# A decoder layer: order of the first transfers, the first norm's root, and self values inside the key projection

## The diff under test

- The transfers start with the first batch's rows, then chunks 0 to 2 and the self biases, then the second batch's rows; the cross biases and masks follow.
- GpSimd's first root and first bias addition come ahead of the clearings of the cross key stacks (`set_ones`); the mask conversions move behind the second batch's norm on VectorE.
- The key projection reads weight columns 32 to 159 in place of 0 to 127: three copies of the keys and the values, in partitions 96 to 127. `v_project S` is gone; the last key block is copied from partitions 0 to 31; the blocks' zeros are written once, ahead of time.
- The transposes that keep TensorE busy are 26 ahead of the first turn (28) and 6 behind it (14).

```diff
-WARM_UP = 28
+WARM_UP = 26
+WARM_AFTER_TURN = 6
...
+        self.v_rows = slice(P - self.VD, P)
+        self.k_rows_used = P - head_dim if causal else P
...
 SYNC_ORDER = """
-load_chunk 0-1, load_x 0, load_biases C, load_chunk 2, load_biases S, load_x 1, load_chunk 3, load_pad 0, load_chunk 4, stack_k S0,
+load_x 0, load_chunk 0-2, load_biases S, load_x 1, load_biases C, load_chunk 3, load_pad 0, load_chunk 4, stack_k S0,
...
 POOL_ORDER = """
-set_ones 0-1, root S0, bias_residual S0.0, root S1, split_low 3, bias_residual S0.1, bias_residual S1.0-1, query_mask 0-1, split_low 4-9,
+root S0, bias_residual S0.0, set_ones 0, root S1, set_ones 1, split_low 3, bias_residual S0.1, bias_residual S1.0-1, query_mask 0-1, split_low 4-9,
...
 SCALAR_ORDER = """
-turned_high S0.0, split_high 0, turned_high S0.1, split_high 1-2, k_high S0, v_bias S0, q_high S0.0, split_high 3, q_high S0.1,
+split_high 0, turned_high S0.0-1, split_high 1-2, k_high S0, v_bias S0, q_high S0.0, split_high 3, q_high S0.1,
...
 VECTOR_ORDER = """
-norm_stats S0, norm_apply S0, turned_low S0.0, set_idents, split_low 0, turned_low S0.1, set_masks, split_low 1-2, k_low S0, k_spread S0,
-v_for_use S0, norm_stats S1, norm_apply S1, q_low S0.0, max_scan S0.0-1, q_low S0.1, max_scan S0.2-4, turned_low S1.0-1, max_scan S0.5-6,
+set_idents, clear_blocks 0, norm_stats S0, clear_blocks 1, norm_apply S0, split_low 0, turned_low S0.0-1, split_low 1-2, k_low S0, k_spread S0, v_for_use S0,
+norm_stats S1, q_low S0.0, norm_apply S1, set_masks, max_scan S0.0-1, q_low S0.1, max_scan S0.2-4, turned_low S1.0-1, max_scan S0.5-6,
...
 TENSOR_ORDER = """
-turn S0.0-1, k_project S0, v_project S0, v_turn S0, q_project S0.0-1, max_unit S0.0-1, turn S1.0, max_unit S0.2-4, turn S1.1,
-max_unit S0.5-6, k_project S1, max_unit S0.7-8, v_project S1, shift_turn S0.0, max_unit S0.9-10, v_turn S1, max_unit S0.11, q_project S1.0,
+turn S0.0-1, k_project S0, v_turn S0, q_project S0.0-1, max_unit S0.0-1, turn S1.0, max_unit S0.2-4, turn S1.1,
+max_unit S0.5-6, k_project S1, max_unit S0.7-8, shift_turn S0.0, max_unit S0.9-10, v_turn S1, max_unit S0.11, q_project S1.0,
...
             def v_bias(A, m):
...
-                act.wait_ge(A.v_ready, m + 1)
-                act.activation(A.v_new[:, :], proj[1][0:A.VD, 0:S], ACT.Identity, bias=A.bv[:, 0:1]).then_inc(A.v_done, 1)
+                if A.causal:
+                    act.wait_ge(A.k_ready, m + 1)
+                else:
+                    act.wait_ge(A.v_ready, m + 1)
+                values = proj[0 if A.causal else 1][A.v_rows, 0:S]
+                act.activation(A.v_new[A.v_rows, :], values, ACT.Identity, bias=A.bv[A.v_rows, 0:1]).then_inc(A.v_done, 1)
...
+            def clear_blocks(m):
+
+                dve.memset(SELF.k_blocks[m][SELF.k_rows_used:P, 0:SELF.NB - 1, :].bitcast(F32), 0.0).then_inc(blocks_zero, 1)
+                dve.memset(SELF.k_blocks[m][0:SELF.k_rows_used, SELF.NB - 1, :].bitcast(F32), 0.0).then_inc(blocks_zero, 1)
...
-                for g in range(A.NB):
-                    dve.tensor_scalar(A.k_blocks[m][:, g, :], A.k_parts[0][:, :].bitcast(F32), A.block_mask[:, g:g + 1], None, ALU.mult).then_inc(A.kb_ready, 1)
+                rows = slice(0, A.k_rows_used)
+                for g in range(A.NB - 1):
+                    dve.tensor_scalar(A.k_blocks[m][rows, g, :], A.k_parts[0][rows, :].bitcast(F32), A.block_mask[rows, g:g + 1], None, ALU.mult).then_inc(A.kb_ready, 1)
+                dve.tensor_copy(A.k_blocks[m][A.k_rows_used:P, A.NB - 1, :], A.k_parts[0][0:A.HD, :].bitcast(F32)).then_inc(A.kb_ready, 1)
...
-                    keep_warm(WARM_UP // 2)
+                    keep_warm(WARM_AFTER_TURN)
...
+                cols = slice(A.VD, A.VD + P) if A.causal else slice(0, P)
...
-                        pe.matmul(proj[0][:, 0:S], A.wkv[part][:, k, 0:P], xt[m][0][:, k, :], start=part == 0 and k == 0, stop=False)
+                        pe.matmul(proj[0][:, 0:S], A.wkv[part][:, k, cols], xt[m][0][:, k, :], start=part == 0 and k == 0, stop=False)
...
                 freed["proj0"] = (A.k_lo, m + 1)
+                if A.causal:
+                    freed["values"] = (A.v_done, m + 1)
```

More of the change, by code:

```diff
@@ L229, in build @@
             A.bk = sb(es, f"{A.name}_bk", [P, 1], F32)
-            A.bv = sb(es, f"{A.name}_bv", [A.VD, 1], F32)
+            A.bv = sb(es, f"{A.name}_bv", [P, 1], F32)
             A.bo = sb(es, f"{A.name}_bo", [P, D], F32)
@@ L233, in build @@
             A.k_parts = [sb(es, f"{A.name}_k{n}", [P, S], F32R) for n in range(2)]
-            A.v_new = sb(es, f"{A.name}_v_new", [A.VD, S], F32)
+            A.v_new = sb(es, f"{A.name}_v_new", [P, S], F32)
             A.v_use = [sb(es, f"{A.name}_v_use{m}", [P, NT, A.KB, 32], F32) for m in range(B)]
@@ L306, in build @@
         pad_loaded, padf_set, mask_q_ready = [sem(f"pad_loaded{m}") for m in range(B)], sem("padf_set"), sem("mask_q_ready")
-        divided = sem("divided")
+        divided, blocks_zero = sem("divided"), sem("blocks_zero")
         for A in (SELF, CROSS):
@@ L410, in load_biases @@
                 sp.dma_start(A.bk[:, :], A.w["bk"]).then_inc(biases_in, 16)
-                sp.dma_start(A.bv[:, :], A.w["bv"]).then_inc(biases_in, 16)
+                sp.dma_start(A.bv[A.v_rows, :], A.w["bv"]).then_inc(biases_in, 16)
                 sp.dma_start(A.bo[:, :], A.w["bo"].partition_broadcast(P)).then_inc(biases_in, 16)
@@ L617, in k_high @@
                         act.wait_ge(k_spilled[m - 1], 16 * 2)
-                act.activation(A.k_parts[0][:, :], proj[0][:, 0:S], ACT.Identity, bias=A.bk[:, 0:1]).then_inc(A.k_hi, 1)
+                rows = slice(0, A.k_rows_used)
+                act.activation(A.k_parts[0][rows, :], proj[0][rows, 0:S], ACT.Identity, bias=A.bk[rows, 0:1]).then_inc(A.k_hi, 1)
             def v_bias(A, m):
@@ L751, in k_low @@
                 dve.wait_ge(A.k_hi, m + 1)
-                dve.scalar_tensor_tensor(out=A.k_parts[1][:, :], in0=proj[0][:, 0:S], scalar=A.bk[:, 0:1],
-                                         in1=A.k_parts[0][:, :].bitcast(F32), op0=ALU.add, op1=ALU.subtract).then_inc(A.k_lo, 1)
+                rows = slice(0, A.k_rows_used)
+                dve.scalar_tensor_tensor(out=A.k_parts[1][rows, :], in0=proj[0][rows, 0:S], scalar=A.bk[rows, 0:1],
+                                         in1=A.k_parts[0][rows, :].bitcast(F32), op0=ALU.add, op1=ALU.subtract).then_inc(A.k_lo, 1)
             def k_spread(A, m):
@@ L758, in k_spread @@
                     dve.wait_ge(ident_set, 8)
+                dve.wait_ge(blocks_zero, 2 * (m + 1))
                 dve.wait_ge(A.k_hi, m + 1)
-                for g in range(A.NB):
-                    dve.tensor_scalar(A.k_blocks[m][:, g, :], A.k_parts[0][:, :].bitcast(F32), A.block_mask[:, g:g + 1], None, ALU.mult).then_inc(A.kb_ready, 1)
+                rows = slice(0, A.k_rows_used)
+                for g in range(A.NB - 1):
+                    dve.tensor_scalar(A.k_blocks[m][rows, g, :], A.k_parts[0][rows, :].bitcast(F32), A.block_mask[rows, g:g + 1], None, ALU.mult).then_inc(A.kb_ready, 1)
+                dve.tensor_copy(A.k_blocks[m][A.k_rows_used:P, A.NB - 1, :], A.k_parts[0][0:A.HD, :].bitcast(F32)).then_inc(A.kb_ready, 1)
             def v_for_use(A, m):
@@ L866, in hidden @@
                 dve.tensor_copy(hid[:, n % RING, cols], h16[:, n % 2, cols]).then_inc(hid_ready, 1)
-            do = dict(split_low=split_low, set_idents=set_idents, set_masks=set_masks, norm_stats=norm_stats, norm_apply=norm_apply, ffn_stats=ffn_stats, ffn_norm=ffn_norm, turned_low=turned_low,
+            do = dict(split_low=split_low, clear_blocks=clear_blocks, set_idents=set_idents, set_masks=set_masks, norm_stats=norm_stats, norm_apply=norm_apply, ffn_stats=ffn_stats, ffn_norm=ffn_norm, turned_low=turned_low,
                       q_low=q_low, k_low=k_low, k_spread=k_spread, v_for_use=v_for_use, max_scan=max_scan,
@@ L891, in wait_free @@
                     pe.wait_ge(*freed[name])
+                if name == "proj0" and "values" in freed:
+                    pe.wait_ge(*freed.pop("values"))
             def three(out, a, b, first, last):
@@ L925, in k_project @@
                 pe.wait_ge(*((A.xt_hi, NT * (m + 1)) if A.causal else (split_hi, ctx_chunk[m] + 1)))
+                cols = slice(A.VD, A.VD + P) if A.causal else slice(0, P)
                 for part in range(2):
                     for k in range(DC):
-                        pe.matmul(proj[0][:, 0:S], A.wkv[part][:, k, 0:P], xt[m][0][:, k, :], start=part == 0 and k == 0, stop=False)
+                        pe.matmul(proj[0][:, 0:S], A.wkv[part][:, k, cols], xt[m][0][:, k, :], start=part == 0 and k == 0, stop=False)
                 projected_ready(A, m, A.wkv_chunk)
                 for k in range(DC):
-                    mm = pe.matmul(proj[0][:, 0:S], A.wkv[0][:, k, 0:P], xt[m][1][:, k, :], start=False, stop=k == DC - 1)
```

(9 more changed lines are left out.)

## The computation

```
x = x + self_attention(layernorm(x))          # 16 heads of 32, ONE key head and ONE value head (32 columns each), causal
x = x + cross_attention(layernorm(x), ctx)    # 32 heads of 16, 8 key groups, masks
x = x + ffn(layernorm(x))                     # 512 -> 2048 -> 512, gelu, float16 in and out
```

## The kernel as it stood

| | before |
|---|---|
| time, median of 3 runs (lowest to highest) | 263.62 us (263.49 to 264.48) |
| span of the profiled execution, slowest core | 259.2 us (cores: 255.0 to 259.2 us) |
| TensorE busy | 236.4 us, 91% |
| VectorE busy | 160.2 us, 62% |
| ScalarE busy | 118.7 us, 46% |
| GpSimd busy | 117.7 us, 45% |
| mean granted TensorE clock of the slowest core | 0.976 |

### One profiled run, no edit

One profiled execution on the slowest core, in us unless ns is written; L12 is line 12 of the kernel. 1 busy time (PEld: TensorE's weight loads), 2 busy tenths in 40 slices (PEclk: granted clock), 3 DMA queues, 4 the chain that ended last, 5 costly groups with the idle time before them and its releaser, 6 DMA issues.

```text
span 259.2 us, 4004 instructions; the slowest of 8 cores (255.0 to 259.2 us)
## 1 busy us (share of the span) xinstructions
PE 236.4 (91%) x1346; PEld 162.7 (63%) x1346; DVE 160.2 (62%) x540; ACT 118.7 (46%) x198; POOL 117.7 (45%) x94
## 2 busy tenths in 40 slices
PE   6289999799889989899999999899989999999992
PEld 6288679343657644565934444454569888988881
DVE  2278793855656797899199989538137462333325
ACT  1052443447242530276456658769954442616200
POOL 8921848233649633052950012685353760424203
PEclk9869999979999999999999999999999999999998
DMA  6970085976267575391207774523451342050004
GB/s 159 260 225 18 21 226 147 256 228 149 95 210 155 112 176 71 79 135 18 86 8 194 88 155 50 162 91 92 151 149 52 94 114 81 3 162 0 3 0 162
DMA packets 26100, 30.03 MB, mean 116 GB/s; under 512 B 3544, under 2 KB 15448, under 8 KB 26072
## 3 DMA queue, kind: packets, MB, share of 16 engines
q1 hardware_dynamic: 26080, 29.78, 45.8%
HBM read 23.71 MB, written 5.87 MB: 114 GB/s over the span
## 4 chain that ended last, share of the span: by engine, by line
PE 60%; DVE 20%; issue 8%; POOL 5%; DMA 3%; SPq 2%; ACT 1%; DVEq 0%; POOLq 0%; ACTq 0%
PE proj L896 16%; PE up L1059 10%; PE down L1075 10%; DVE max L793 7%; PE score L1001 4%; DVE cross_row_max L793 4%; PE heads_ps L1026 4%; PE max L973 3%; PE score L1004 3%; PE sums_ps L1026 3%; DMA self_q_stack<-self_q_rows 2%; PE proj L908 2%; POOL cross_k_stack L511 1%; POOL cross_k_stack L509 1%; PE proj L928 1%
## 5 line engine op out<-in xcount | busy, mean ns | idle before, releaser
L793 DVE CUSTOM_DVE_ANT_0 max<-max,mask_q 128x256 f32<-128x256 f32 x128 | 49.9, 456 | 2.2 <-issue 2.1
L643 ACT ACTIVATE probs<-score,padc_f 128x512 f32<-128x512 f32 x56 | 37.3, 691 | 16.7 <-PE score L1004 14.6
L866 DVE CAST hid<-h 128x256 fp32r<-128x256 f16 (+1 forms) x28 | 18.3, 666 | 28.8 <-ACT h L670 17.0
L1059 PE MATMUL up<-xf,w0r 128*128 128x256 f32 (+1 forms) x224 | 32.1, 299 | 1.1 <-ACT h L670 1.1
L538 POOL TENSOR_TENSOR w0r<-stage,w0r 128x1024 fp32r<-128x1024 f32 x8 | 19.5, 2440 | 29.1 <-ACT w0r L589 29.1
L1059 PEld LDWEIGHTS up<-xf,w0r 128*128 128x128 f32 x224 | 29.8, 190 | 3.9 <-issue 2.1
L973 PE MATMUL max<-cross_k_blocks,q 128*128 128x512 f32 x64 | 29.5, 485 | 2.0 <-DVE cross_row_max L793 1.5
L1075 PE MATMUL down<-w1r,hid 128*128 128x512 f32 x128 | 31.1, 393 | 0.0
L670 ACT ACTIVATE h<-up,bias 128x256 f16<-128x256 f32 (+1 forms) x28 | 13.8, 502 | 29.8 <-PE up L1059 22.7
L1075 PEld LDWEIGHTS down<-w1r,hid 128*128 128x128 f32 x128 | 23.5, 188 | 5.1 <-DVE hid L866 0.5
L538 POOL TENSOR_TENSOR w1r<-stage,w1r 128x1024 fp32r<-128x1024 f32 x8 | 19.2, 2406 | 16.4 <-ACT w1r L589 16.4
(11 more groups left out here) (142 smaller groups left out, 385.8 us busy)
## 6 DMA issues: line engine op xcount, KB each, us to landing
stage<-in_w SPq DMA_DIRECT2D x16, 512.0 KB, 4.2
self_q_stack<-self_q_rows SPq DMA_DIRECT2D x12, 256.0 KB, 5.6
cross_q_stack<-cross_q_rows SPq DMA_DIRECT2D x12, 256.0 KB, 6.2
self_q_rows<-q SPq DMA_DIRECT2D x8, 256.0 KB, 3.6
cross_q_rows<-q SPq DMA_DIRECT2D x8, 256.0 KB, 3.0
probs<-in_self_wq SPq DMA_DIRECT2D x2, 512.0 KB, 5.8
x_keep<-in_x SPq DMA_DIRECT2D x4, 256.0 KB, 6.7
stage<-in_ctx_t SPq DMA_DIRECT2D x2, 512.0 KB, 7.4
```

Of the source, the lines that this page charges most:

```text
L643: act.activation(probs[:, place, u % 4, :], score_bank(A, m, u)[1][:, :], ACT.Exp, bias=pad, scale=A.scale).then_inc(A.exp_done, 1)
L793: mx = dve.tensor_tensor_reduce(one, one, mask_q[m][:, qt, :], 1.0, -FLOOR, ALU.add, ALU.max, A.row_max[:, qt, blk + j, c:c + 1])
L866: dve.tensor_copy(hid[:, n % RING, cols], h16[:, n % 2, cols]).then_inc(hid_ready, 1)
L1059: mm = pe.matmul(up_ps[n % 2][:, t0 * P:t1 * P], w0r[f // 4 % 3][h][:, k, f % 4 * P:(f % 4 + 1) * P], xf[:, k, t0 * P:t1 * P], start=(k == ...
```

## Timing with the edit

New time over old: 1.0225, so slower.

| | before | after |
|---|---|---|
| time, median of 4 runs each (lowest to highest) | 263.56 us (262.27 to 264.48) | 269.72 us (267.38 to 271.40) |
| ratio after to before, 95% interval | | 1.0225 (1.0136 to 1.0313) |
| span of the profiled execution, slowest core (all cores) | 259.2 us (255.0 to 259.2) | 267.8 us (258.2 to 267.8) |
| VectorE busy | 160.2 us | 177.3 us |
| GpSimd busy | 117.7 us | 119.2 us |

The change made the kernel slower by 2.25% (1.4% to 3.1% by the interval). Ratios leave disturbed runs out, so they can differ a little from the quotient of two medians over all runs.

The account below looks back on a forecast made before the run. The prediction took a serial start to bound the kernel ahead of the first projections. It summed 263.6 - 7.5 (start) - 0.6 (second batch) + 0.4 (lost in waits) to about 255.9 us, range 254.2 to 258.4.

Parts of the forecast that it names:

- The start: Ahead of the first query projection: rows issued first and an earlier root start it at about 14.5 us, 7.5 earlier.
- The parts named for the turns: Statistics, aggregation, root and norm, about 1.4, 0.3, 1.0 and 0.6 us, put turns at about 8.6 with waits.
- What follows the first query projection: Everything behind hangs on earlier work, not absolute transfer times, so nearly all of the 7.5 us is kept.
- what is lost in waits: Behind the first query projection: 0.4 us added to the forecast time.
- the second batch's gain: Value projection gone where TensorE is full; VectorE, nearly full ahead of it, receives mask conversions, so 0.6 us counted.
- The value projection: First batch: its 1.37 us go, but its bias copy is then exposed, net 0.8 us; one as long leaves the second.
- The way to the other side: Late wq second half and biases start the query projection no sooner, moved conversions delay row maxima: about 265 us; slower 0.01.

## Looking back

### Why the prediction was wrong

The prediction was 255.9 us, range 254.2 to 258.4; measured were 269.72 us, and a change forecast as 3% faster, with a chance of 0.01 for slower, was 2.25% slower.

**The main cause.** The change lets GpSimd's long instructions (the clearings of the cross key stacks, the splits of weights, the bias additions) run at the same time as VectorE's copies, conversions and multiplications by a scalar from SBUF to SBUF, and these are then held until a GpSimd instruction ends. On the slowest profiled core the key blocks took 4.86 us for three (0.87 where the clearings came ahead of the root), the second batch's norm 4.03 (1.00 where GpSimd was kept off), and the three mask conversions 5.1 (0.8 likewise): 11.3 us in all, worked out from the traces. The first row maximum was taken at 31.99 us there, and at 29.89 to 31.99 over the eight cores; in a kernel with all of the change in, but with the clearings moved away and GpSimd made to wait for VectorE at two places, it was taken at 20.25 on the same core and at 20.25 to 25.43 over the eight. That kernel took 258.63 us, 0.9783 of the kernel before (0.9717 to 0.9850), against 1.0225 for the change.

**The start: right, but for its clock.** It was said that the rows, issued first, land by about 5.5 us, that the turns start at about 8.6 and run at full clock, and that the first query projection starts at about 14.5. The statistics began at 4.63, the turns at 7.98, eight of them took 1.12 us in place of 1.97, and the projection started at 14.87. (The parts named for the turns add up to 8.8, not 8.6.) But the sum took it for granted that the projection then runs as fast as before. Its first half took 4.64 us on core 6, at a granted clock of 0.71 from 16 to 20 us, where half of it took 3.0 before at 1.00, and its second half paused until 20.22, waiting for the held key blocks and the copy of the values behind them.

**What follows the first query projection: here the sum failed.** The step was that nearly all of the 7.5 us won at the start is kept, with 0.4 us for what is lost in waits, and that the mask conversions moved to VectorE only lower the second batch's gain to 0.6 us. On core 6 the projection started 7.2 us earlier than before and the first row maximum 3.4 us later, so that some 10.6 us were lost between the two, against the 11.3 us of held instructions above. The durations of VectorE's instructions were carried over from the trace of before, where GpSimd was idle from 15.65 to 24.14 us, when the masks were converted and the key blocks written. Beside GpSimd's clearings from 8 to 12 us VectorE had only statistics to do. The prediction moved the clearings off the chain and never asked where they would land. In the kernel before, with nothing changed but the clearings moved behind the first root, the root ended at 11.57 us in place of 13.07 on one core (the norm behind it started at 11.61 to 13.68 over the eight, 13.10 before), and the time rose to 268.34 us (ratio 1.0182, 1.0075 to 1.0289).

This was to be read beforehand in the Trainium skill, page "SBUF — State Buffer", section "Who interferes with whom": copies, casts and `tensor_scalar` on VectorE can, when their operands meet its conditions, hold a port pair that GpSimd shares, whichever engine starts first keeps it for the whole instruction, and the other blocks fully. The trace agrees: a conversion of 0.42 us took 2.55 beside a split of 2.40. The same section says that a `tensor_reduce` never contends on this chip. The row maxima, beside GpSimd in both kernels, had a median of 0.684 us before and after, which agrees; but they read PSUM, so no run here shows it for a reduction that reads SBUF.

**The second batch: a further collision and the clock.** The three slowest cores (267.8, 267.4 and 266.5 us) are exactly those on which the last key block of the second batch met a split: 2.33 us for an instruction of 0.29. These are the rows of core 6, and of core 7, which ended at 258.2 us:

```profile
L778 DVE CAST self_k_blocks<-self_k x1: 2334/2334/2334, 45.8 to 45.8; 32x256 fp32r<-32x256 f32 x1
```

```profile
L778 DVE CAST self_k_blocks<-self_k x1: 286/286/286, 41.6 to 41.6; 32x256 fp32r<-32x256 f32 x1
```

TensorE, left without work, came back at a lower clock: the granted clock of core 6 was 0.57 from 32 to 40 us and 0.71 from 50 to 60, and 24 matmuls of the second batch's query projection took 5.24 us on its chain where the like 24 took 2.86 on core 7. Core 6 ended 8.6 us later than before; by the two chains, 3.4 us were lost up to the first row maximum, 3.4 in the second batch's key blocks (4.6 for 1.1) and 2.4 in these 24 matmuls, which as an estimate makes 9.2. Since the time is that of the slowest of eight cores, a collision that only some cores meet is paid in full: in each of the four runs of the change the slowest core ended 8 to 11 us behind the fastest. The spread alone proves nothing, though: it was 4.2 us in the profiled run of before, and 2.7 to 8.9 us in 26 further runs of that kernel.

**The value projection: mis-sized.** Its removal was counted as 0.8 us in the first batch and part of 0.6 in the second. With the folded values alone the first query projection began 0.3 us earlier in the median of the cores, and the kernel stood at 1.0017 of before (0.9972 to 1.0063).

**The way to the other side.** A slower outcome was priced at about 265 us, and put on the query weights (wq) and the biases landing late and on the moved mask conversions standing ahead of the row maxima. The second half of wq did land only at 12.09 us, and the key and value copies stood behind its split on ScalarE; but the first projection started on time, and with these transfers unchanged the kernel ran at 0.9783. The conversions did stand ahead of the first row maximum, for 5.1 us, but left alone they take 0.8 at that same place. The direction of that rival was right by luck; its mechanism was not, since none of it speaks of GpSimd.

How the distance from 255.9 to 258.63 us divides is open. In the kernel with the clearings moved away and the two waits, the first query projection took 7.5 us in the median of the cores against 6.0 before, so the clock can account for about 1.5 us (an estimate), and one of the first key pieces was still held. The cores also differ: in one run of it a core at a mean clock of 0.999 ended at 248.4 us and one at 0.981 at 256.5.

### What to carry to other kernels

When work is moved off the chain on one of GpSimd and VectorE, list what the other engine will be doing at its new time; a duration read from a trace holds only for the neighbour it had there. Look in the trace for a VectorE copy, cast or multiplication by a scalar that ends with a GpSimd instruction, and let the longer engine wait for the shorter: two waits on GpSimd alone were worth 3% here. In a kernel whose time is that of its slowest core, a collision that only some cores meet counts in full.

### What was not expected of the hardware

- A clearing, which reads nothing, holds VectorE as well as a sum or a difference does: 4.71 us for four blocks of 0.34 beside two clearings of 1.8 us.
- A clearing of one partition (1x2048, 1.83 us) takes as long as one of 97 partitions (1.80), and holds VectorE as long.
- GpSimd's instructions come 0.06 us apart, and behind each of the two clearings VectorE got one copy through: two norms of 0.5 us took 4.03 us. A row of short copies can thus be held once for each GpSimd instruction; whether one long copy loses less was not measured.
- It goes both ways: a bias addition of 1.26 us on GpSimd took 2.23 us in the kernel after, where VectorE began a difference of two SBUF operands (1.23 us) 0.12 us ahead of it.
